# Mixture-of-experts recurrence on eight cores: experts five chunks behind, gated by VectorE out of PSUM, and another beginning

## What was changed

- In the loop the experts of chunk j are multiplied five iterations behind instead of one. The first expert matmul comes in iteration 4; in iterations 2 to 4 half of their places hold a small fill matmul (`fill`), and the last five chunks' experts stand behind the loop.
- ScalarE's copy `experts_out` and the ring `z_raw` are gone. VectorE multiplies the gates with the expert bank in PSUM, six iterations behind, and that product frees the bank (`gated`) for TensorE. GpSimd no longer does two of the gate products (`gate_beside`).
- One queue, SyncE's, loads x in parts of 2, 2 and 4 chunks, then 8 each, with bias and state after the second part and the expert weights after the third.
- The weights' norms, scales and parts are taken out of the beginning and put into the work of chunks 1 to 4. State and bias are prepared between VectorE's Newton steps; the loop begins at iteration 2, with the recurrence of chunk 1 and the product of chunk 2 written out ahead of it.
- The routing of a group takes fewer operations (one reduction for both sums, a maximum against the scaled divisor, one reciprocal for the factor), and groups have four chunks up to chunk 59. The state update stands ahead of the replacements and the last routing steps.
- The turned rows in fp16 get a ring of 10 instead of 8, and chunk 1 turns and squares in a spare PSUM bank.

```diff
@@ -26,13 +26,14 @@
 LOWEST = -3.4028234663852886e38
 GROUP = 4
 
-PAIRS = 48
+PAIRS = 60
...
+X_PARTS = [(0, 2), (2, 4), (4, 8)] + [(n, n + 8) for n in range(8, CHUNKS, 8)]
 NORM_GROUPS = [(0, 2), (2, 8)] + [(n, n + 8) for n in range(8, CHUNKS, 8)]
 NEWTON_STEPS = 3
...
@@ -42,26 +43,23 @@
...
-
 MARKED, CHOSEN, GATES = 1, 2, 3
 
-GATE_ITER = [max(GROUP_END[GROUP_OF[j]] + GATES, j + (GROUP + GATES - 1 if j < PAIRS - GROUP else
-                                                      GATES + 2 if j < PAIRS else GATES + 1))
-             for j in range(CHUNKS)]
+
+EXPERT_LAG, GATE_LAG = 5, 6
 DIRECT = CHUNKS - 2
-QUARTERED = CHUNKS - 6
-SUM_ITER = [GATE_ITER[j] + (j < DIRECT) for j in range(CHUNKS)]
+QUARTERED = CHUNKS - 7
+SUM_ITER = [j + GATE_LAG + 1 for j in range(CHUNKS)]
 SILU_ITER = [SUM_ITER[j] + 1 for j in GROUP_END]
-BESIDE = [CHUNKS - 5, CHUNKS - 3]
+FIRST_ITER = 2
 LAST_ITER = CHUNKS - 1
-OUT_ITER = [n + 2 if n + 2 < LAST_ITER or n + 1 >= LAST_ITER else n + 1 for n in SILU_ITER]
-
-STATS_ITER = [0 if j < 14 else 1 if j < 16 else j // GROUP * GROUP - 14 + j % GROUP // 2 for j in range(CHUNKS)]
+OUT_ITER = [n + 2 for n in SILU_ITER]
+
+STATS_ITER = [1 if j < 16 else j // GROUP * GROUP - 14 + j % GROUP // 2 for j in range(CHUNKS)]
 
 
 X_RING = 8
-Z_RING = 10
+T_RING = 10
 S_RING = 6
 G_RING = 3
 E_BANKS = 2
...
@@ -304,12 +298,12 @@
         @block.sync
         def _(sp):
             for n, (a, b) in enumerate(x_parts):
+                sp.dma_start(x_all[:, a:b, :], x_in[:, a:b, :]).then_inc(x_loaded[n], 16)
                 if n == 1:
-
-                    sp.wait_ge(small_loaded, 32)
+                    sp.dma_start(bias_eta[:], bias_in.broadcast_to([P, VR + 1])).then_inc(small_loaded, 16)
+                    sp.dma_start(state_raw[:], state_in).then_inc(small_loaded, 16)
                 if n == 2:
-                    sp.wait_ge(w_loaded, 16)
-                sp.dma_start(x_all[:, a:b, :], x_in[:, a:b, :]).then_inc(x_loaded[n], 16)
+                    sp.dma_start(w_raw[:], expert_in).then_inc(w_loaded, 16)
...
 
-            def gate_beside(j):
-
-                pool.wait_ge(experts_ready, j + 1)
-                pool.wait_ge(gate_ready, GROUP_OF[j] + 1)
-                pool.wait_ge(paired, j - 2)
-                nc.gpsimd.tensor_tensor(prod[:, j % 3], z_raw[:, j % Z_RING],
-                                        gate[:, j, :].unsqueeze(2).broadcast_to([P, EXPERTS, COLS]),
-                                        ALU.mult).then_inc(gated_beside, 1)
-
             def pairs(j):
 
-                if j in BESIDE:
-                    pool.wait_ge(gated_beside, BESIDE.index(j) + 1)
-                else:
-                    pool.wait_ge(gated, gated_by_vector(j))
-                if 3 <= j < QUARTERED + 3:
-                    pool.wait_ge(quartered, j - 2)
-                if j >= QUARTERED + 3:
-                    pool.wait_ge(summed, j - 2)
+                pool.wait_ge(gated, j + 1)
+                if j >= 3:
+                    pool.wait_ge(quartered if j < QUARTERED + 3 else summed, j - 2)
...
-            act.dma_start(bias_eta[:], bias_in.broadcast_to([P, VR + 1])).then_inc(small_loaded, 16)
-            act.dma_start(state_raw[:], state_in).then_inc(small_loaded, 16)
-            act.dma_start(w_raw[:], expert_in).then_inc(w_loaded, 16)
...
-            def experts_out(j):
-                act.wait_ge(experts_done, j + 1)
-                if j >= Z_RING:
-                    act.wait_ge(gated, j - Z_RING + 1)
-                nc.scalar.activation(z_raw[:, j % Z_RING], e_bank[j % E_BANKS][:], ACT.Copy).then_inc(experts_ready, 1)
-
...
             def gate_experts(j):
-                dve.wait_ge(experts_ready, j + 1)
+                dve.wait_ge(experts_done, j + 1)
                 dve.wait_ge(gate_ready, GROUP_OF[j] + 1)
-                if 3 <= j < DIRECT + 3:
-                    dve.wait_ge(paired, j - 2)
-                if j >= DIRECT + 3:
-                    dve.wait_ge(summed, j - 2)
-                nc.vector.tensor_tensor(prod[:, j % 3], z_raw[:, j % Z_RING],
+                if j >= 3:
+                    dve.wait_ge(paired if j < DIRECT + 3 else summed, j - 2)
+                nc.vector.tensor_tensor(prod[:, j % 3], e_bank[j % E_BANKS][:],
                                         gate[:, j, :].unsqueeze(2).broadcast_to([P, EXPERTS, COLS]),
                                         ALU.mult).then_inc(gated, 1)
...
             def both_sums(g):
+
                 r, n = g % G_RING, size(g)
                 dve.wait_ge(route[g % G_RING], ROUTE * (g // G_RING) + 1)
-                nc.vector.tensor_reduce(sel_sum[:, r, 0:n], sel[:, r, 0:n], AX.X, ALU.add).then_inc(route[g % G_RING], 1)
-                nc.vector.tensor_reduce(ex_sum[:, r, 0:n], ex[:, r, 0:n], AX.X, ALU.add).then_inc(route[g % G_RING], 1)
+                nc.vector.tensor_reduce(sums[:, r, :, 0:n], sel_ex[:, r, :, 0:n], AX.X, ALU.add).then_inc(route[g % G_RING], 1)
 
             def denominator(g):
+
+                r, n = g % G_RING, size(g)
+                dve.wait_ge(route[g % G_RING], ROUTE * (g // G_RING) + 2)
+                nc.vector.scalar_tensor_tensor(out=denom[:, r, 0:n], in0=sums[:, r, 1, 0:n], scalar=EPS,
+                                               in1=sums[:, r, 0, 0:n], op0=ALU.mult, op1=ALU.add).then_inc(route[g % G_RING], 1)
+
+            def guarded_divisor(g):
+
                 r, n = g % G_RING, size(g)
                 dve.wait_ge(route[g % G_RING], ROUTE * (g // G_RING) + 3)
-                nc.vector.scalar_tensor_tensor(out=denom[:, r, 0:n], in0=ex_sum[:, r, 0:n], scalar=EPS,
-                                               in1=sel_sum[:, r, 0:n], op0=ALU.mult, op1=ALU.add).then_inc(route[g % G_RING], 1)
+                nc.vector.scalar_tensor_tensor(out=bound[:, r, 0:n], in0=denom[:, r, 0:n], scalar=EPS,
+                                               in1=sums[:, r, 0, 0:n], op0=ALU.mult, op1=ALU.max).then_inc(route[g % G_RING], 1)
+
+            def gate_factor(g):
+                r, n = g % G_RING, size(g)
+                dve.wait_ge(route[g % G_RING], ROUTE * (g // G_RING) + 4)
+                nc.vector.reciprocal(factor[:, r, 0:n], bound[:, r, 0:n]).then_inc(route[g % G_RING], 1)
 
             def one_over_denominator(g):
                 r, n = g % G_RING, size(g)
-                dve.wait_ge(route[g % G_RING], ROUTE * (g // G_RING) + 4)
                 nc.vector.reciprocal(rdenom[:, r, 0:n], denom[:, r, 0:n]).then_inc(route[g % G_RING], 1)
 
             def weights_total(g):
                 r, n = g % G_RING, size(g)
-                dve.wait_ge(route[g % G_RING], ROUTE * (g // G_RING) + 5)
-                nc.vector.tensor_tensor(total[:, r, 0:n], sel_sum[:, r, 0:n], rdenom[:, r, 0:n],
-                                        ALU.mult).then_inc(route[g % G_RING], 1)
-
-            def guarded_total(g):
-                r, n = g % G_RING, size(g)
                 dve.wait_ge(route[g % G_RING], ROUTE * (g // G_RING) + 6)
-                nc.vector.tensor_scalar(acc[:, r, 0:n], total[:, r, 0:n], EPS, None, ALU.max).then_inc(route[g % G_RING], 1)
-                nc.vector.tensor_scalar(eps_term[:, of(g)], total[:, r, 0:n], 0.5 * EPS, None,
-                                        ALU.mult).then_inc(eps_ready, 1)
-
-            def one_over_total(g):
-                r, n = g % G_RING, size(g)
-                dve.wait_ge(route[g % G_RING], ROUTE * (g // G_RING) + 7)
-                nc.vector.reciprocal(racc[:, r, 0:n], acc[:, r, 0:n]).then_inc(route[g % G_RING], 1)
-
-            def gate_factor(g):
-                r, n = g % G_RING, size(g)
-                dve.wait_ge(route[g % G_RING], ROUTE * (g // G_RING) + 8)
-                nc.vector.tensor_tensor(factor[:, r, 0:n], rdenom[:, r, 0:n], racc[:, r, 0:n],
-                                        ALU.mult).then_inc(route[g % G_RING], 1)
+                nc.vector.scalar_tensor_tensor(out=eps_term[:, of(g)], in0=sums[:, r, 0, 0:n], scalar=0.5 * EPS,
+                                               in1=rdenom[:, r, 0:n], op0=ALU.mult, op1=ALU.mult).then_inc(eps_ready, 1)
 
             def gates(g):
                 r, n = g % G_RING, size(g)
-                dve.wait_ge(route[g % G_RING], ROUTE * (g // G_RING) + 9)
+                dve.wait_ge(route[g % G_RING], ROUTE * (g // G_RING) + 5)
...
                 newton_op(0, m)
             scaled_deviations(0)
             scaled_masks()
-            weight_norms()
             for j in range(2, 8):
                 statistics(j)
-                if j >= 4:
-                    scale_op(j - 4)
-            masked_gram(0)
+            early_low()
             for j in range(2, 8):
                 mean_and_variance(j)
-                if j >= 5:
-                    scale_op(j - 1)
+            masked_gram(0)
             guesses(1)
+            masked_gram(1)
             for m in range(EARLY_OPS):
                 newton_op(1, m)
-                if m == 3:
```

(223 more changed lines are left out.)

215 lines of the change are left out of this document (113 added, 102 removed).

## The program it belongs to

```python
def layernorm(x): return (x - mean(x)) / sqrt(var(x) + 1e-5)
xn = layernorm(x)                                   # x: (8, 1024, 256)
# linear recurrence: a 256 x 256 state, updated by each of 1024 steps of 8 rows
v = xn @ Wkv[256:].T + bkv[256:]
def step(W, xt, vt):
    y = xt @ W.T
    gW = 2 / (8 * 256) * ((y - vt).T @ xt)
    return W - eta * gW, y                          # s collects y
# 16 experts, the best 6 of each row
probs = softmax(xn @ router_w.T + router_b)
top_p = top_k(probs, 6); top_p /= sum(top_p) + EPS
gate = scatter(top_p); acc = maximum(sum(gate), EPS)
out = sum(xn @ expert_w[e] * gate[:, e] for e in range(16)) / acc
g = silu(out + EPS * sum(top_p))
result = x + s * g
```

## Baseline

| what | value |
|---|---|
| time, median of 3 | 298.9 us |
| profiled execution, slowest core | span 297.0 us, cores 292.3 to 297.0 us |
| TensorE matmuls | 267.3 us, 90% |
| VectorE | 252.6 us, 85% |
| ScalarE | 183.9 us, 62% |
| GpSimd | 208.0 us, 70% |
| DMA | 10.67 MB, nearly all in the first 35 us |

### Its profile

The page is one execution under the profiler, slowest core; times in us unless marked ns, Lnnn a source line. Parts: engine busy times, 40 slices in busy tenths (PEclk is TensorE's granted clock), DMA queues, the critical chain, the costliest instruction groups (busy, mean ns, idle before and its releaser), DMA issues.

```text
span 297.0 us, 9640 instructions; the slowest of 8 cores (292.3 to 297.0 us)
## 1 busy us (share of the span) xinstructions
PE 267.3 (90%) x2800; PEld 255.6 (86%) x2800; DVE 252.6 (85%) x1174; ACT 183.9 (62%) x682; POOL 208.0 (70%) x478
## 2 busy tenths in 40 slices
PE   6389999999999999999999999999999898999920
PEld 6378999999999999989999899989998898999820
DVE  0798566889999989998999989998989998888995
ACT  1325567666767676667777676767666676665420
POOL 3045362486868876798769785997679987877683
PEclk9685799999999999999999999999999999999995
DMA  3899700000000000000000000000000000000000
GB/s 90 245 302 319 264 2 3 1 2 3 1 11 3 11 2 11 2 10 4 1 12 2 10 3 12 1 11 3 10 3 11 2 2 11 12 7 7 8 1 18
DMA packets 4658, 10.67 MB, mean 36 GB/s; under 512 B 1664, under 2 KB 3328, under 8 KB 3712
## 3 DMA queue, kind: packets, MB, share of 16 engines
q1 hardware_dynamic: 4176, 9.44, 10.3%
q10 hardware_dynamic: 432, 0.63, 0.8%
HBM read 9.02 MB, written 1.05 MB: 34 GB/s over the span
## 4 chain that ended last, share of the span: by engine, by line
PE 55%; DVE 31%; issue 6%; POOL 3%; DMA 2%; ACT 1%; DVEq 0%; POOLq 0%
PE e_bank L1227 17%; PE chain_bank L1193 10%; DVE prod L855 5%; PE chain_bank L1207 4%; PE t_bank L1112 3%; DVE total L915 3%; PE factor_bank L1170 3%; DVE acc L921 3%; PE power_bank L1156 3%; PE factor_bank L1164 3%; DMA x_all<-x_rows 2%; PE power_bank L1145 2%; DVE state_vr L844 2%; PE chain_bank L1201 2%; DVE stats L781 2%
## 5 line engine op out<-in xcount | busy, mean ns | idle before, releaser
L1227 PE MATMUL e_bank<-w_hi,xt_lo 128*128 128x256 f16 x256 | 68.6, 274 | 0.0
L408 POOL TENSOR_TENSOR pair<-prod 128x256 f32<-128x256 f32 x62 | 46.8, 755 | 27.1 <-DVE prod L855 27.1
L1227 PE MATMUL e_bank<-w_lo,xt_hi 128*128 128x256 f16 x256 | 65.1, 273 | 0.0
L1227 PE MATMUL e_bank<-w_hi,xt_hi 128*128 128x256 f16 x256 | 64.8, 276 | 0.0
L376 POOL TENSOR_TENSOR xt_lo<-xt,xt_hi 128x256 f16<-128x256 f32 x64 | 42.8, 669 | 26.2 <-ACT xt L574 24.1
L568 ACT ACTIVATE xt_hi<-t_bank 128x256 f16<-128x256 f32 x64 | 24.5, 383 | 46.5 <-PE t_bank L1112 46.5
L1193 PE MATMUL chain_bank<-state_vr,xt 128*128 128x80 f32 x256 | 44.9, 272 | 6.6 <-DVE state_vr L844 5.5
L1193 PEld LDWEIGHTS chain_bank<-state_vr,xt 128*128 128x128 f32 x256 | 38.8, 195 | 11.0 <-DVE state_vr L844 10.6
L855 DVE TENSOR_TENSOR prod<-z_raw,gate 128x512 f32<-128x512 f32 x62 | 43.3, 700 | 0.1
L555 ACT ACTIVATE xs<-x_all,shift,root 128x256 f32<-128x256 f32 x64 | 37.9, 596 | 2.0 <-DVE shift L740 1.5
L562 ACT ACTIVATE z_raw<-e_bank 128x512 f32<-128x512 f32 x64 | 37.6, 588 | 0.6 <-PE e_bank L1227 0.5
(11 more groups left out here) (117 smaller groups left out, 850.0 us busy)
## 6 DMA issues: line engine op xcount, KB each, us to landing
x_all<-x_rows SPq DMA_DIRECT2D x7, 1024.0 KB, 16.6
x_all<-x_rows SPq DMA_DIRECT2D x1, 768.0 KB, 4.5
out_rows<-z_sum SPq DMA_DIRECT2D x12, 64.0 KB, 1.7
w_raw<-experts ACTq DMA_DIRECT2D x1, 512.0 KB, 7.7
x_all<-x_rows SPq DMA_DIRECT2D x1, 256.0 KB, 7.1
out_rows<-z_sum SPq DMA_DIRECT2D x8, 32.0 KB, 1.5
state_raw<-state_t ACTq DMA_DIRECT2D x1, 80.0 KB, 7.1
bias_eta<-bias ACTq DMA_DIRECT2D x1, 24.5 KB, 4.6
```

The costliest lines, as they stand in the source:

```text
L408: nc.gpsimd.tensor_tensor(pair[:, j % 3].rearrange("p e c -> p (e c)"), prod[:, j % 3, 0:half].rearrange("p e c -> p (e c)"), prod[:, j % ...
L1227: ins = nc.tensor.matmul(bank[:, own, :], x, w[:, own, :], start=(piece == 0), stop=(piece == PIECES - 1), skip_group_check=True)
```

## Expected

It took TensorE to bound the middle, with VectorE nearly as full. From 298.9 us, -10 in the beginning, -3 in the middle and +3 in the tail gave 289 us, between 281 and 296 us.

## On the chip

New time over old: 0.973, so faster.

The changed kernel takes 290.75 us (median; before, beside it, 298.69 us): 0.973 of the time before, 95% interval 0.969 to 0.977. The profiled execution has a span of 289.3 us, against 297.0 us.

The account below looks back on a forecast made before the run.

Parts of the forecast that it names:

- updates issued ahead: Middle: state updates ahead of the replacements, with fewer routing operations and groups of four to chunk 59, shorten VectorE's queue; no own size.
- The middle gives 0.05 us a period, 3 us: Middle, 59 periods of 4.0 us: TensorE's work stays, only waits can go, 0.05 us a period, 3 us.
- ScalarE's copy does not end the waits: Middle: ScalarE loses its copy, but its time is not what ends the waits; no gain counted.
- The gate product keeps its 0.68 us: Middle: VectorE's gate product still takes 0.68 us after the change.
- The beginning gives 10 us: Beginning: first recurrence product at 19.5 us instead of 23.22, chunk 4's at 34.5 instead of 44.74; 10 us earlier.
- four periods of 3.7 us without experts: Beginning: from the first recurrence product at 19.5 us, four periods without experts bring chunk 4's to 34.5; before, 5.4 each.
- The tail gives back 3 us: Tail: seven gate products instead of three on VectorE, 2.7 us, and two more sums, less 1 us of routing; 3 us added.
- The strongest other side: Late gate products stop TensorE 0.1 us in 58 periods (6 us), no middle gain, beginning's halved: 303 us; slower given 0.08.

## Looking back

### Why the prediction was right on the time and wrong on where it comes from

The forecast was 289 us (281 to 296), faster; 290.75 us was measured. The sum behind it was -10 us in the beginning, -3 us in the middle, +3 us in the tail. Cut at VectorE's state updates of chunks 5 and 62, these parts take 52.3, 228.2 and 16.5 us before. The traces of the slowest cores say -0.7, -8.9 and +1.9 us. Two terms missed by much, one by 9.3 us too much and one by 5.9 us too little, and nearly cancelled: that the total came out is luck.

**The main cause of the gain is the shorter routing on VectorE, in the middle.** With that part alone put into the old kernel (eight small operations a group of chunks instead of eleven, and the state update ahead of the last ones) the time fell from 299.11 to 291.14 us, to 0.973 of before, as much as with the whole change. In the traces of the slowest cores, 8.6 us apart, 4.8 us of that lie in the middle, 1.1 in the tail and 2.7 in the beginning, where some 1.5 are no more than the spread between cores. With everything but that part the time stayed at 0.998 (297.74 us): its own 4.6 us in the middle were nearly given back by a longer tail. Against that kernel the shorter routing takes 4.3 us from the middle and 2.3 from the tail. The old kernel's middle ran 57 periods of 4.0 us, and in an iteration that routes a group the state update that TensorE waits for stood behind a gapless queue of VectorE operations. Two of them, `total` (a product) and `acc` (a maximum with a constant), took 0.72 and 0.60 us for four elements a partition, each ending when a GpSimd operation did, where reciprocals of that size took 0.18. That GpSimd holds them up is read from such ends, 22 of 22 within 0.06 us; no run took GpSimd's work away to show it.

The Trainium skill, page "SBUF — State Buffer", section "SBUF: two separate sides", says that VectorE and GpSimd share one port pair as an exclusive lock: a VectorE operation in a mode that uses both ports, or with two SBUF inputs beside a GpSimd operation that reads SBUF, and the GpSimd operation block each other, and the one that starts first keeps the pair to its end. The trace agrees: `total`, which has two SBUF inputs, ended at 194.89 us, and GpSimd's pair sum, begun 0.03 us ahead of it, at 194.86.

**The update's place alone is worth almost nothing.** Moving only the update ahead of three of them gave 0.997: the period up to the moved update fell from 5.17 to 4.34 us and the next rose from 3.22 to 4.04. With the operations gone as well the pair fell from 8.39 to 7.91 us. So "updates issued ahead", one of the three sources that the prediction named for the middle, gives 0.2 of its 8.9 us.

**"The middle gives 0.05 us a period, 3 us"** had the right mechanism, waits of TensorE for VectorE's queue, and named its three sources, but was mis-sized: 8.9 us over 57 periods are 0.16 us each. The term was a guess. The old kernel's window of 40 us shows TensorE idle for 2.0 us, 0.2 us a period, and the guess took a quarter of that without a reason; and the updates of chunks 41 and 42, 5.17 and 3.22 us after the ones ahead of them, where the next two periods are 3.77 and 3.69 us, stood in its trace and were not looked at period by period. The shorter routing took 4.8 us of the middle when put in alone, 3.4 of it ahead of chunk 48. Behind chunk 48 the changed kernel has another 3.8 us less than that, with groups of four there instead of two, and with the old routing put back it still has them; that the groups are what does it was not run by itself.

**"ScalarE's copy does not end the waits"** held: with the copy put back the middle grew by 0.5 us only. **"The gate product keeps its 0.68 us"** held as well: it is 0.68 us out of PSUM (mean 0.677 between 60 and 260 us, before 0.700).

**"The beginning gives 10 us"** failed. Its first half was better than forecast: the first recurrence product starts at 16.23 us instead of 23.22, where 19.5 was expected. The change also puts more idle matmuls ahead of it (37 in the beginning instead of 25, 24 of them instead of 12 at the very start), and the granted clock between 10 and 15 us is 1.00 on all cores, where it was 0.50 to 0.66 before; what that is worth beside the earlier loads was not run by itself. The step that failed is "four periods of 3.7 us without experts": they took 25.7 us, 6.4 each, so that chunk 4's product came at 41.94 and not 34.5 us. The 3.7 us had no source in the rows, and the mean of 5.4 us that it replaced hid one long period: the old kernel's updates of chunks 0 to 4 are 8.1, 3.1, 3.8 and 4.3 us apart on its slowest core, the changed kernel's 4.8, 10.5, 5.4 and 5.7. Two causes, of about the same size:

- VectorE's work was moved, not removed. Between chunks 1 and 2 it has the statistics of chunks 8 to 15 and the scales of the weights; from the update of chunk 1 to that of chunk 2 it took 9.2 to 10.5 us, 5.5 us or more over the 3.7, and on core 0 VectorE is idle for only 1.1 of its 9.2 us. With the statistics moved behind the residual of chunk 2, TensorE's wait for the factor (1.85 us) turned into one of 3.29 us for the state, and the update came no earlier. That the sum of the work sets this period is argued from there; no run took the work out.
- Behind this wait the granted clock of TensorE falls from 1.00 to 0.50, the lower of its two levels (1.2 GHz), on all eight cores, and stays there up to 50 us on the slowest. (That core had been at 0.50 from 24 to 28 us too; TensorE had waited 0.80 us for ScalarE there, at 22 us.) With eight idle matmuls in the place of the wait, the clock held on six of eight cores, the update of chunk 5 came at 43.9 to 45.3 us there instead of 46.3 to 51.6, and the time was 0.959 of before instead of 0.973, 4 us by the ratios and 2.5 by the medians. From the update of chunk 0 to that of chunk 4 a core that held the clock took 20.4 us, 5.6 more than four times 3.7, and the slowest core of the changed kernel 26.4. The Trainium skill, page "TensorE: Matmul & The Clock Gate", section "Part 1: The HAM clock gate", states that the throttled level is the default and that activity releases it. The trace agrees: on core 0 the clock is 0.57 between 30 and 35 us behind the wait, and 1.00 there with the matmuls in it. TensorE does 33 matmuls in 5 us at 0.50 and 57 at 1.00.

**"The tail gives back 3 us"** was right in kind and about right in size: 1.9 us in all. It is the sum of a gain and a loss. With the shorter routing alone the tail fell from 16.5 to 15.4 us, and with all but the routing it rose to 20.7 us. With ScalarE's copy put back it was 20.3 us, so that gating from PSUM, which the sum did not count here, spares 1.9 us.

**The strongest other side**, TensorE stopped by banks that VectorE frees late, did not come: TensorE is busy for 39.74 of 40 us between 205 and 245 us, more than before, and the only wait for such a bank that the trace shows behind 60 us is one of 0.4 us in the tail. The beginning's gain was more than halved, but not by loads that come late, as this side had it: the first product was 7.0 us earlier.

### What to carry to other kernels

When two engines are both nearly full, look at the period, not at the mean: the updates 5.2 and 3.2 us apart showed which iteration carried a queue that the slower one then paid for. Take small operations out of a full VectorE queue rather than reorder them: here three fewer a group, with the update moved, gave 2.7% of the time, and the move alone 0.3%. To begin with those that take several times the length of their like beside GpSimd follows from the rows and was not tried by itself. Work moved out of a beginning still has to fit into the engine that does it; and where a wait there costs TensorE its clock, a few idle matmuls in the wait can be worth more than the wait itself (here 2.5 to 4 us for a wait of 1.85 us). When two runs differ in their beginnings, compare all cores and not only the slowest: here the slowest shows a gain of 0.7 us and the mean core one of 2.4.

### What the runs showed of the hardware

- Operations of VectorE on four elements a partition take 0.15 to 0.20 us or up to 0.72 us in the same iteration, and the long ones end with a GpSimd operation: `bound` takes 0.63 us on average between 60 and 260 us, the reciprocal behind it 0.18. The form alone does not decide it: in the old kernel `total` and `factor` are both products of two tensors in SBUF, and `total` takes 0.50 us on average, `factor` 0.16.
- Cores that run the same instructions lose the clock at different times. In the run with the eight matmuls, core 0 kept 1.00 from 20 to 50 us and core 4 was at 0.74 between 20 and 25 us with as much TensorE work in that stretch (4.10 against 3.89 us busy of 5) and nearly as much in the 5 us ahead of it (4.39 against 4.60). What decides this was not found.
